# Feed-forward of a fused attention and expert layer: router in column groups, expert weights multiplied into the gate by GpSimd, rows turned by VectorE

## What was changed

`product` and `down_unit` put the parts that need the low half last and wait for it there. `route` makes the logits with the 32-column router weights stationary and the tokens moving, each quarter of the tokens in its own group of 32 output partitions; VectorE then turns the logits. From the second batch on TensorE does not turn the rows: VectorE turns them in 32x32 blocks and 16 DMAs regroup the blocks. The router's weights are turned by VectorE, stored to DRAM and loaded back broadcast over the partitions; GpSimd multiplies them into the halved gate, so that the selector matmul, VectorE's multiply from its bank and the turning of weights on TensorE are gone. The routing arithmetic is cut in two parts, in units 4 and 5. The final layer norm's wide passes go from GpSimd to ScalarE.

```diff
@@ TensorE
 def route(b, dst):
-    pe.wait_ge(y_raw_set, pe.snap(b + 1))
-    for q in range(TT):
-        for d in range(DC):
-            mm = pe.matmul(dst[:, q * P:(q + 1) * P], y_raw[:, d, q * P:(q + 1) * P],
-                           w_g[:, d], start=(d == 0), stop=(d == DC - 1))
+    if isinstance(b, int) and b < 2: pe.wait_ge(y_raw_set, b + 1)
+    else: pe.wait_ge(y_in, pe.snap(256 * b - 256))
+    for d in range(DC):
+        rows = y_raw[:, d].rearrange("p (i t c) -> p t i c", i=4, t=TT)
+        for q in range(TT):
+            mm = pe.matmul(dst[SLOTS * q:SLOTS * q + SLOTS, 0:P], w_g[:, d], rows[:, q],
+                           start=(d == 0), stop=(d == DC - 1))
@@ down_unit: the low products in a second loop, behind their own wait
-    mm = pe.matmul(dst, h_lo[:, SLOT[u], cols], w_out_hi[:, u], start=False, stop=(u == UNITS - 1 and q % 2 == 1))
+pe.wait_ge(h_lo_set[u % 2], pe.snap(b * (UNITS // 2) + u // 2 + 2))
+for q in range(TT):
+    dst = bank[6 + q // 2][:, (q % 2) * DIM:(q % 2) * DIM + DIM]
+    mm = pe.matmul(dst, h_lo[:, SLOT[u], q * P:(q + 1) * P], w_out_hi[:, u], start=False,
+                   stop=(u == UNITS - 1 and q % 2 == 1))
@@ ff_batch on TensorE
-    weights_turned()
     pe.wait_ge(y_hi_set, b1)
-    pe.wait_ge(y_lo_set, b1)
...
-            turn(pe.snap(b + 1))
...
-        pe.matmul(bank[4 + e % 2][:], sel[:, e], w_rows, start=True, stop=True)\
-          .then_inc(widened[e % 2], 1)
@@ ff_batch on VectorE
-    dve.wait_ge(widened[u % 2], at_e[u // 2])
-    dve.tensor_tensor(hidden[:, u % 2], bank[4 + u % 2][:], hidden[:, u % 2], ALU.mult)
+    if u in (4, 4 + 1) and more and not first:
+        route(dve.snap(b + 1), bank[5], u - 4)
+    if u == 6 and ahead:
+        rows_cut(2 if first else dve.snap(b + 2))
     if u == UNITS - 1 and more:
         low_rows(dve.snap(b + 1))
@@ ff_batch on GpSimd
+    if u == 2 and not first:
+        deviations(pool.snap(b + BATCH - 1))
+    pool.wait_ge(w_loaded[e // 2], given)
+    pool.wait_ge(half_set[u % 2], at[u // 2 + 1])
+    pool.tensor_tensor(hidden[:, u % 4], w_b[e // 2][:, e % 2], half_pre[:, u % 2], ALU.mult)\
+        .then_inc(weighted[u % 2], 1)
...
-    pool.tensor_tensor(z[:], z[:], mv[:, :, 0:1].to_broadcast(wide), ALU.subtract)
-    pool.tensor_tensor(z[:], z[:], rstd[:].rearrange("p (t a) -> p t a", a=1).to_broadcast(wide), ALU.mult)
@@ SyncE
+def weights_in(b, k):
+    rows = w_dram[b].rearrange("(t s) q -> s t q", t=TT)[2 * k:2 * k + 2]
+    for e in range(2):
+        sp.dma_start(w_b[k][:, e].rearrange("p (t q) -> p t q", t=TT),
+                     rows[e:e + 1].to_broadcast([P, TT, P])).then_inc(w_loaded[k], 16)
+def rows_regrouped(b):
+    sp.wait_ge(y_cut, sp.snap(2 * b - 2))
+    sp.wait_ge(y_lo_set, b)
+    for j in range(4):
+        for i in range(4):
+            sp.dma_start(y_raw[32 * j:32 * j + 32, :, i * P:(i + 1) * P],
+                         y_blk[32 * i:32 * i + 32, j]).then_inc(y_in, 16)
```

More of the change, by code:

```diff
@@ L150, in program @@
         b_up = sb("b_up", [P, UNITS])
-        b_down = sb("b_down", [EXPERTS, DIM])
-        sel_raw = view(4096, ROUTED * P).rearrange("p (u m) -> p u m", u=ROUTED)
+        b_down = sb("b_down", [P, DIM])
+        b_part = sb("b_part", [P, 2])
+        w_b = [view(at, 2 * SEQ).rearrange("p (e q) -> p e q", e=2) for at in (4096, 5120, 13312)]
         before = sb("before", [P, EXPERTS * EXPERTS])
+        gate_t = k_rope[:, 0:P].rearrange("p (t s) -> p t s", t=TT)
         gate = sb("gate", [P, TT, EXPERTS])
@@ L395, in _ @@
+            weights_out(0)
+            sp.wait_ge(pv, BATCH * PAIRS + 2)
+            for k in range(3):
+                weights_in(0, k)
             sp.wait_ge(z_set, BATCH + 1)
             sp.dma_start(y_res[:].rearrange("p t d -> p (t d)"), x1_dram[0]).then_inc(y_res_loaded, 16)
+            def rows_regrouped(b):
[5 more added lines that the diff above has]
+                                     y_blk[32 * i:32 * i + 32, j]).then_inc(y_in, 16)
@@ new lines, in rows_out, with weights_ahead @@
+            def rows_out(b):
+                sp.wait_ge(z2_set[TT - 1], sp.snap(b + 2))
+                sp.dma_start(y_res[:].rearrange("p t d -> p (t d)"), x1_dram[b + 1]).then_inc(y_res_loaded, 16)
+                sp.wait_ge(x1_set, sp.snap(b + BATCH + 2))
+                sp.dma_start(out[b], z[:]).then_inc(stored, 16)
+            def weights_ahead(b):
+                nb, made = sp.snap(b + 1), [sp.snap(b * (ROUTED // 2) + k + 1) for k in range(2)]
+                weights_out(nb)
+                for k in range(2):
+                    for s in weighted:
+                        sp.wait_ge(s, made[k])
+                    weights_in(nb, k)
@@ new lines, in last_weights_in, with ff_batch @@
+            def last_weights_in(b):
+                used = sp.snap(sp.snap(b - 1) * (ROUTED // 2) + ROUTED // 2)
+                for s in weighted:
+                    sp.wait_ge(s, used)
+                weights_in(b, 2)
+            def ff_batch(b, ahead):
+                rows_regrouped(sp.snap(b + 1))
+                last_weights_in(b)
+                if ahead:
+                    sp.dma_start(y_tok.rearrange("p t d -> p (t d)"), x1_dram[b + 2]).then_inc(y_loaded, 16)
+                rows_out(sp.snap(b - 1))
+                weights_ahead(b)
@@ L412, in _ @@
[L412 to L415, removed]
+            with sp.Fori(1, BATCH - 2) as b:
+                ff_batch(b, True)
+            ff_batch(BATCH - 2, False)
+            last_weights_in(BATCH - 1)
+            rows_out(BATCH - 2)
+            sp.wait_ge(x1_set, 2 * BATCH + 1)
+            sp.dma_start(out[BATCH - 1], z[:]).then_inc(stored, 16)
             sp.wait_ge(stored, 16 * BATCH + 16)
@@ L635, in _, with product @@
                 values_of(items[6], kt)
-            pe.wait_ge(small_loaded, 16 * 6)
+            pe.wait_ge(small_loaded, 16 * 7)
             route(0, bank[4])
             project(items[5])
-            def product(dst, w, unit):
+            def product(dst, w, unit, late=None):
+                if late is not None:
+                    for d in range(DC):
+                        pe.matmul(dst, w[:, 0, d, unit], y_hi[:, d], start=(d == 0), stop=False)
+                        pe.matmul(dst, w[:, 1, d, unit], y_hi[:, d], start=False, stop=False)
+                    pe.wait_ge(y_lo_set, late)
+                    for d in range(DC):
+                        mm = pe.matmul(dst, w[:, 0, d, unit], y_lo[:, d], start=False, stop=(d == DC - 1))
+                    return mm
                 for d in range(DC):
@@ L693, in ff_batch @@
                             pe.wait_ge(gated[u % 2], at_e[u // 2 - 1])
-                        elif more:
-                            pe.wait_ge(y_raw_set, pe.snap(b + 2))
+                        elif first:
+                            pe.wait_ge(y_raw_set, 2)
+                        else:
+                            pe.wait_ge(gated[u % 2], at_e[0])
                         product(bank[2 + u % 2][:], w_in_v, ROUTED + u - SHARED).then_inc(pre[u % 2], 1)
@@ L700, in ff_batch @@
                     if u == 1:
[L701 to L707, removed]
-                            turn(pe.snap(b + 1))
-                            if first:
-                                weights_turned()
-                        if not first:
+                        if first:
+                            pe.wait_ge(exp_done[3], BATCH * PAIRS + 1)
+                            turn(1)
+                        else:
                             down_unit(before_b, UNITS - 1)
-                        if more and not first:
-                            route(pe.snap(b + 1), bank[5])
                     if first and u == 2:
@@ L720, in ff_batch @@
                         project(items[7])
+                        route(1, bank[5])
+                    if u == 4 and more and not first:
                         route(pe.snap(b + 1), bank[5])
[L722 to L732, removed]
-                        pe.matmul(bank[4 + e % 2][:], sel[:, e], w_rows, start=True, stop=True)\
-                          .then_inc(widened[e % 2], 1)
                     if first and u == 3:
-                        pe.wait_ge(fw_hi_set, 4)
                         pe.wait_ge(fw_lo_set, 2)
@@ L925, in take_rows @@
                 act.wait_ge(y_turned, act.snap(b + 1))
-                act.copy(y_raw[:, 0], bank[at][:])
-                act.copy(y_raw[:, 1], bank[at + 1][:]).then_inc(y_raw_set, 1)
+                for d in range(DC):
+                    op = act.copy(y_raw[:, d].rearrange("p (i t c) -> p t i c", i=4, t=TT),
+                                  bank[at + d][:].rearrange("p (t i c) -> p t i c", t=TT, i=4))
+                op.then_inc(y_raw_set, 1)
             def high_rows(b):
-                act.wait_ge(y_raw_set, act.snap(b + 1))
-                act.copy(y_hi[:], y_raw[:]).then_inc(y_hi_set, 1)
+                if isinstance(b, int) and b < 2:
```

(132 more changed lines are left out.)

218 lines of the change are left out of this document (93 added, 125 removed).

## The computation

```python
gate = xf @ Wg + bg                       # 8 logits a token
vals, ids = top_k(gate, 6)
w = softmax(gate kept at the 6 largest)[:, :6] * mask
g = einsum(xf, Wgate) + bgate             # 6 experts, hidden size 128
u = einsum(xf, Wup) + bup
h = silu(g) * u
routed = einsum(einsum(h, Wdown) + bdown, w)
share = silu(xf @ Ws_up + bs_up) @ Ws_down + bs_down
x = layernorm(x + routed + share)         # x is f32 throughout
```

## Where the time went without the edit

| what | value |
|---|---|
| median of 3 runs | 1235.71 us (1234.0 to 1237.1) |
| profiled execution, its own time | 1232.11 us |
| its span | 1230.2 us |
| PE busy in the span | 1155.5 us (94%) |
| DVE / ACT / POOL busy | 969.2 / 743.6 / 753.4 us |

### One profiled run, no edit

The page is one execution under the profiler, slowest core; times in us unless marked ns, Lnnn a source line. Parts: engine busy times, 40 slices in busy tenths (PEclk is TensorE's granted clock), DMA queues, the critical chain, the costliest instruction groups (busy, mean ns, idle before and its releaser), DMA issues.

```text
span 1230.2 us, 18996 instructions
## 1 busy us (share of the span) xinstructions
PE 1155.5 (94%) x5680; PEld 786.8 (64%) x5680; DVE 969.2 (79%) x1304; ACT 743.6 (60%) x1671; POOL 753.4 (61%) x568
## 2 busy tenths in 40 slices
PE   6899999999999999999999999999859999999995
PEld 4655565665556556655655665565537888888884
DVE  3687889889888988988898898889826766677764
ACT  3666667666667766676676667667724454544451
POOL 2666676766767676776767677676804534444443
PEclk9999999999999999999999999999969999999998
DMA  8378778688887878888787888878860111111011
GB/s 334 90 187 196 178 188 214 172 196 200 206 195 186 211 173 198 198 206 197 187 210 174 199 197 206 195 173 210 216 170 18 52 51 51 34 51 51 17 35 35
DMA packets 109119, 192.36 MB, mean 156 GB/s; under 512 B 30104, under 2 KB 67744, under 8 KB 108576
## 3 DMA queue, kind: packets, MB, share of 16 engines
q1 hardware_dynamic: 63456, 168.45, 54.7%
q10 hardware_dynamic: 45632, 23.55, 8.1%
HBM read 44.06 MB, written 9.44 MB: 43 GB/s over the span
## 4 chain that ended last, share of the span: by engine, by line
POOL 32%; PE 27%; issue 18%; DVE 7%; ACT 6%; SPq 5%; DMA 3%; ACTq 1%; POOLq 1%; DVEq 0%
POOL q_lo L1343 7%; POOL roped L1359 5%; POOL roped L1361 5%; POOL roped L1351 4%; POOL roped L1349 4%; SPq L339 4%; PE s_bank L642 4%; PE s_bank L643 4%; PE s_bank L644 4%; POOL u_lo L1338 3%; DVE arena L1061 3%; PE u_bank L492 3%; PE z_bank L659 1%; PE z_bank L661 1%; PE z_bank L660 1%
## 5 line engine op out<-in xcount | busy, mean ns | idle before, releaser
L862 ACT ACTIVATE arena<-s_bank,neg_max 128x512 f32<-128x512 f32 x512 | 347.0, 684 | 118.7 <-DVE neg_max L1114 113.9
L1114 DVE TENSOR_REDUCE neg_max<-s_bank 128x2 f32<-128x1024 f32 x256 | 307.9, 1203 | 59.5 <-PE s_bank L532 59.3
L1061 DVE STREAM_TRANSPOSE arena<-arena 128x1024 f32<-128x1024 f32 x256 | 316.0, 1234 | 21.8 <-DMA arena<-arena 12.1
L1343 POOL TENSOR_TENSOR q_lo<-roped,q_hi 128x512 fp32r<-128x512 f32 x128 | 169.6, 1325 | 187.5 <-ACT q_hi L795 187.5
L492 PE MATMUL u_bank<-arena,v_lat 128*64 128x512 f32 x1024 | 250.5, 611 | 19.3 <-DMA arena<-arena 19.0
L530 PE MATMUL s_bank<-k_split,q_hi 128*128 128x512 f32 x512 | 215.5, 421 | 10.5 <-POOL q_lo L1343 4.7
L532 PE MATMUL s_bank<-k_split,q_lo 128*128 128x512 f32 x512 | 201.1, 393 | 0.0
L531 PE MATMUL s_bank<-k_split,q_hi 128*128 128x512 f32 x512 | 200.5, 392 | 0.0
L1409 POOL TENSOR_TENSOR u_lo<-arena,u_hi 128x512 fp32r<-128x512 f32 x64 | 87.5, 1369 | 166.1 <-ACT u_hi L947 166.1
L492 PEld LDWEIGHTS u_bank<-arena,v_lat 128*64 128x64 f32 x1024 | 62.9, 137 | 141.2 <-issue 114.7
L530 PEld LDWEIGHTS s_bank<-k_split,q_hi 128*128 128x128 f32 x512 | 96.0, 188 | 84.5 <-POOL q_lo L1343 41.1
(11 more groups left out here) (154 smaller groups left out, 2179.8 us busy)
## 6 DMA issues: line engine op xcount, KB each, us to landing
arena<-arena SPq DMA_DIRECT2D x1024, 128.0 KB, 3.7
inv_b<-inv_scratch ACTq DMA_DIRECT2D x126, 128.0 KB, 4.1
x_t<-in_xT SPq DMA_DIRECT2D x8, 512.0 KB, 4.2
x_b<-in_x SPq DMA_DIRECT2D x8, 512.0 KB, 4.0
k_split<-k_split ACTq DMA_DIRECT2D x16, 256.0 KB, 6.3
x_scratch<-z SPq DMA_DIRECT2D x8, 512.0 KB, 3.6
x_t<-x_scratch SPq DMA_DIRECT2D x8, 512.0 KB, 4.2
x_b<-x_scratch SPq DMA_DIRECT2D x8, 512.0 KB, 3.2
```

Of the source, the lines that this page charges most:

```text
L862: e = act.activation(probs[:, k % 2, m * SEQ:(m + 1) * SEQ], s_bank[k % 2][:, m], ACT.Exp, bias=neg_max[:, S.buf, j:j + 1], accum_out=sums ...
L1061: dve.transpose(rows[:, k // 2, 8 * (k % 2):8 * (k % 2) + 8], probs[:, k % 2].rearrange("p (a g c) -> p a g c", a=8, g=4)).then_inc(turned ...
L1114: dve.tensor_reduce(neg_max[:, S.buf, 2 * k:2 * k + 2], s_bank[k % 2][:], AX.X, ALU.max, negate=True).then_inc(rowmax[k], 1)
L1343: pool.tensor_tensor(q_lo[:, Q.buf, h], roped[:, h], q_hi[:, Q.buf, h].bitcast(F32), ALU.subtract)\
```

## Expected

TensorE was taken to bound the feed-forward: 3.7 us saved less a 0.7 us stall, 18 us over six batches, about 2 each for first and last, 3 at the end; 25 us in sum, 1211 us, 1203 to 1221 eight times in ten.

## On the chip

New time over old: 1.0257, so slower.

The kernel takes 1267.89 us (median of 4 runs, 1263.98 to 1270.09) against 1235.39 us before: ratio 1.0257, 95% interval 1.0232 to 1.0281. It is 32.5 us slower.

A forecast was written before the change was run, and what follows sets the result against it.

The forecast's parts named there:

- TensorE sets the pace: Feed-forward: TensorE, busy 35.36 us of a batch, bounds the time, so removed matmuls save theirs if other engines keep up.
- A steady batch takes 35.6 us: Feed-forward before the change: length of one steady batch, with VectorE busy 25.1, ScalarE 17.5 and GpSimd 15.6 us.
- TensorE's work falls by 3.7 us a batch: Feed-forward: widening matmuls save 1.4 us, row transposes 1.0, weight transposes about half of that, the router 0.8.
- the guessed 0.8: Router on TensorE: narrow weights and four column groups save 0.8 us of the 1.8 us for 16 passes.
- A stall of 0.7 us at the batch's edge: Batch edge: last silu waits for a GpSimd pass of about 1.36 us, low rows follow on VectorE; TensorE stalls 0.7 us.
- the 3.0 us of the forecast: Steady batch of the feed-forward: net gain, the 3.7 us saved on TensorE less the 0.7 us stall.
- Neither GpSimd nor VectorE becomes the limit by its sum: Feed-forward batch: GpSimd goes from 15.6 to about 20 us, VectorE falls a little, so neither sum limits.
- VectorE's passes may grow beside a busier GpSimd: Feed-forward: both engines share work on the same tiles, so VectorE's passes may lengthen; no size given.
- The first and the last batch give 2 us each, and the end 3 us: First and last batches save about 2 us each; wide passes moved to ScalarE and overlapping low products save 3 us.
- The way to the other side: Every batch: the second-layer serial chain falls behind TensorE, plus DMA waits; 4 us over savings, about 1243 us; slower 0.04.

## Looking back

### Why the prediction was wrong

The prediction was 1211 us, 25 us faster; the kernel took 1267.9 us, 32.5 us slower than before.

The main cause of the slowdown is GpSimd's new pass that multiplies the router's weights into the halved gate, ahead of the silu. With the loads of weights left out but for the first batch, the kernel took 1267.7 us with the pass and 1213.9 us without it. With the pass kept in GpSimd's program but the silu no longer waiting for it, it took 1226.1 us. So the pass's place in the chain is worth 42 us and its presence on GpSimd 12 us. With the multiply put back on VectorE and nothing else changed, the kernel took 1242.2 us, 26 us less than with it on GpSimd.

How it acts: VectorE works its list in order. In the batch that was read it stood 4.8 us idle ahead of the silus of units 2, 3 and 4, for GpSimd's pass. 2.79 us of that were unit 2's, whose pass stood on GpSimd behind the reciprocal root of the previous batch's norm, and that one had waited 2.60 us for VectorE. The routing, the cut of the rows and the low rows of the next batch come behind them in the list, and the low rows come last. TensorE waited 4.35 us for them at the batch edge, and its granted clock was 0.50 (1.2 GHz) for the next 5.8 us, in which half of the time, 2.9 us, is lost. It also waited 0.94 us for a gate, and the batch took 40.5 us, where the kernel before takes 36.5. Without the pass the batch took 33.75 us, with a wait of 1.41 us and no fall of the clock. The differences, 2.9 + 2.9 + 0.9 us, make up the 6.8 us between the two.

Point by point:

- TensorE sets the pace, and matmuls that go away are worth their time if the others keep up: right, and the condition is what failed. Without the pass the kernel is 1.7% faster than before.
- A steady batch takes 35.6 us: misread. The window was 0.9 us short of a batch, and from one batch's router to the next it is 36.5 us. Nothing in the sum hung on it, but what was saved has to be measured against it.
- TensorE's work falls by 3.7 us a batch: right in its parts and a little low. The batch of 33.75 us less its wait of 1.41 us is 32.3 us, against 36.5 us before, so 4.2 us. Most of the difference is the router, which gained 1.2 us and not the guessed 0.8: its 16 passes went from 1.8 to 0.6 us, from their start to that of the next matmul.
- A stall of 0.7 us at the batch's edge: this is the step that failed. It was worked out for unit 7 alone, as if VectorE were free when that unit's silu could start. It was 4.35 us in the batch read and 3.4 to 5.7 us over the seven edges, and the loss at half clock behind it wasn't in the sum at all. That TensorE needs the low rows 3.8 us after the last projection was right (3.9 us); they came 4.35 us later than that. Even without the weighting pass the stall was 1.41 us, twice the 0.7 us, and the batch gained 2.75 us (36.5 to 33.75 us) against the 3.0 us of the forecast. A part of it is order: with the low rows and the cut of the next rows taken ahead of unit 7's silu the waits were 0.9 to 2.2 us and the kernel took 1251.2 us.
- Neither GpSimd nor VectorE becomes the limit by its sum: true of the sums (VectorE 161 us of 240, GpSimd 117), and of no help, as what counts is when one pass at the end of the list is done.
- VectorE's passes may grow beside a busier GpSimd: right in kind. With the loads left out, the silu's mean was 1.25 us with the pass in the chain, 0.83 us with it beside the chain and 0.73 us without, while the gate, which reads PSUM, stayed at 0.75 us. In the kernel before it was 0.94 us, so only the pass in the chain made it longer than before. The Trainium skill, SBUF — State Buffer, section "Who interferes with whom", says that a VectorE instruction with two SBUF inputs contends with a GpSimd instruction that reads SBUF. The trace agrees: of the two, the silu has both inputs in SBUF, and it went from 0.69 up to 1.77 us, 1.76 us where a GpSimd pass had started 0.07 us ahead of it.
- The first and the last batch give 2 us each, and the end 3 us: both batches lost. The first took 28.4 us against 23.7 us from its first halving to that of unit 4, with GpSimd 5.8 us idle until its first load of weights. From the last batch's first product to the end it was 55.0 us against 49.9 us, with one more wait for low rows, 4.06 us, in it. At the very end, from the reciprocal root to the issue of the last store, the wide passes on ScalarE saved 1.5 us (4.86 to 3.34 us).
- The way to the other side that was named was the right one: the serial chain of statistics, deviations, weighting, silu and gate falls behind TensorE. It was given 4 in 100, and its price, 1243 us, doesn't fit its own condition: 4 us a batch over what is saved are 32 us over eight batches, so about 1268 us. 1243 us comes out if the 4 us are the whole loss and 3 us are saved. Measured, the batch read lost 4.0 us net (40.5 against 36.5 us) and 8.2 us in all: 4.35 us of waiting at the edge, 2.9 us by the clock and 0.94 us for a gate. The waits for loads that it put on top were not what counted.

The loads were no main cause, yet not free: leaving them out changed nothing by itself, and took off 12.9 us once the low rows came earlier.

The kernel with the multiply on VectorE is still 7 us behind the kernel before, and its trace says where: a steady batch takes 37.8 us against 36.5 us, with a wait of 3.96 us for the low rows and about 3.3 us at half clock behind it.

What stays open: the two mendings, the multiply on VectorE and the low rows earlier, weren't tried together. Nor was the order of GpSimd's own list, the reciprocal root behind unit 2's weighting pass, so how much of the 42 us of the pass's place in the chain is owed to that order isn't shown.

### What to carry to other kernels

An engine at 99% busy has no slack at its hand-overs, so a change that takes work off it must be judged by the finishing time of the one pass it waits for, walked through the other engine's list in order, and not by the other engines' busy sums. Passes given to an engine with room are dear if they lie between two steps of the chain: here six passes of 1.4 us a batch on GpSimd cost 6.7 us a batch (53.8 us over eight batches). Put what the pacing engine waits for first in the list of the engine that makes it.

### What the runs showed of the hardware

- Waits of TensorE of 1.4 us at the edges, in the kernel without the weighting pass, left its granted clock at full (0.28 us for the next 256-column matmul), while one of 4.35 us was followed by 5.8 us at half clock (0.41 us for the same). In between, with the multiply on VectorE, waits of 3.96 us were followed by about 3.3 us at half clock, which began 0.9 us after TensorE had gone on. So the wait of 4.35 us cost nearly 3 us on top of itself.
- A chain through GpSimd can line its passes up with VectorE's two-input passes: 48 passes on GpSimd with the same inputs left a mean silu of 1.25 us when the silu followed them, and 0.83 us when it didn't.
- Sixteen router passes with 32 columns of weights held and the tokens moving, each quarter of the tokens in its own group of output partitions, took 0.6 us from their start to the next matmul, where 16 with the tokens held and the weights moving, padded to 128 columns, took 1.8 us.
